# Attention and quantised feed-forward over 32 items: new orders on all engines, no loop, weight rounding on VectorE

### What is the reference?

```python
# cross attention: queries from layernorm(x), keys and values from both
xn, ln = layernorm(ctx, gm, bm), layernorm(_layernorm(x), gl, bl)
q  = ln @ Wq                                   # 512 -> 512, 8 heads of 64
kv = concatenate([xn, ln], axis=-2) @ Wkv      # 512 keys
attn = softmax(q / scale @ k.T)
x = x + tanh(g_xattn) * ((attn @ v) @ Wout)
# feed-forward with 8-bit activations and ternary weights
def bit_linear(x, w):      # act_quant: round(x * 127/max|x|) ; weight_quant: clip(round(w / mean|w|), -1, 1)
    return einsum(act_quant(x), weight_quant(w))
h = bit_linear(_layernorm(x), w1)              # 512 -> 2048
h = silu(depthwise_conv1d(h, conv_w, conv_b))  # 3 taps along the tokens
x = x + tanh(g_ffn) * bit_linear(h, w2)        # 2048 -> 512
```

### What does the change do?

All engines get new per-iteration orders, and `USES` follows TensorE's. The loop is gone: all 37 iterations are written out. f1(0), k(2), the last scores unit, first_units, probs_lo(5), x_moments and others move over the iteration border (t-3 becomes t-4, and so on). The projection weights are loaded, split and used one at a time instead of together at the end of iteration 0. The eight 128x4096 rounding passes (add_magic, take_magic), which GpSimd did in one stretch in iteration 2, are done by VectorE, in pieces in iterations 2 and 3. The transposes of the weights stand within iteration 3 and wait only for the banks that they take. The core of the diff; the orders of SyncE, TensorE and ScalarE, and most of VectorE's, are changed in the same manner:

```diff
 LAST = B + 5
-LOOP0, LOOP1 = 6, B - 2
-WEIGHTS = 3
...
         USES = [
+            ("d1", 0, 4, sig.dq1_ready, 1, 1), ("k", 2, 2, sig.k_lo, DT, 3), ("f1", 0, 4, sig.u_ready, FCH, 1),
             ("f1", 1, 4, sig.u_ready, FCH, 2), ("f1", 2, 4, sig.u_ready, FCH, 3), ("f1", 3, 4, sig.u_ready, FCH, 4),
-            ("ctxT", 0, 1, sig.zT_ready, 8, 2), ("f1", 4, 4, sig.u_ready, FCH, 5), ("ctxT", 1, 1, sig.zT_ready, 8, 4),
-            ("f1", 5, 4, sig.u_ready, FCH, 6), ("k", 3, 2, sig.k_lo, DT, 4), ("f1", 6, 4, sig.u_ready, FCH, 7),
-            ("v", 2, 2, sig.v_lo, KT, 3), ("q", 1, 2, sig.q_lo, 2, 2), ("v", 3, 2, sig.v_lo, KT, 4),
-            ("f2", 0, 5, sig.out_ready, TT, 1), ("xT", 0, 1, sig.zT_ready, 8, 6), ("xT", 1, 1, sig.zT_ready, 8, 8),
-            ("f1", 7, 4, sig.u_ready, FCH, 8), ("f2", 1, 5, sig.out_ready, TT, 2), ("v", 0, 1, sig.v_lo, KT, 1),
-            ("wo", 0, 3, sig.x1_ready, TT, 1), ("wo", 1, 3, sig.x1_ready, TT, 2), ("v", 1, 1, sig.v_lo, KT, 2),
-            ("q", 0, 1, sig.q_lo, 2, 1), ("amax", 0, 4, sig.am2_ready, 1, 1), ("k", 0, 1, sig.k_lo, DT, 1),
-            ("k", 1, 1, sig.k_lo, DT, 2), ("s2", 0, 4, sig.sc2_ready, 1, 1), ("d1", 0, 3, sig.dq1_ready, 1, 1),
-            ("k", 2, 1, sig.k_lo, DT, 3), ("f1", 0, 3, sig.u_ready, FCH, 1), ("pad", 29, None, None, 0, 0),
+            ("f1", 4, 4, sig.u_ready, FCH, 5), ("ctxT", 0, 1, sig.zT_ready, 8, 2), ("ctxT", 1, 1, sig.zT_ready, 8, 4),
+            ("v", 2, 2, sig.v_lo, KT, 3), ("f1", 5, 4, sig.u_ready, FCH, 6), ("k", 3, 2, sig.k_lo, DT, 4),
+            ("f2", 0, 5, sig.out_ready, TT, 1), ("q", 1, 2, sig.q_lo, 2, 2), ("f1", 6, 4, sig.u_ready, FCH, 7),
+            ("v", 3, 2, sig.v_lo, KT, 4), ("f1", 7, 4, sig.u_ready, FCH, 8), ("f2", 1, 5, sig.out_ready, TT, 2),
+            ("xT", 0, 1, sig.zT_ready, 8, 6), ("xT", 1, 1, sig.zT_ready, 8, 8), ("wo", 0, 3, sig.x1_ready, TT, 1),
+            ("wo", 1, 3, sig.x1_ready, TT, 2), ("v", 0, 1, sig.v_lo, KT, 1), ("v", 1, 1, sig.v_lo, KT, 2),
+            ("k", 0, 1, sig.k_lo, DT, 1), ("amax", 0, 4, sig.am2_ready, 1, 1), ("q", 0, 1, sig.q_lo, 2, 1),
+            ("s2", 0, 4, sig.sc2_ready, 1, 1), ("k", 1, 1, sig.k_lo, DT, 2), ("pad", 29, None, None, 0, 0),
         ]
         assert len(USES) % GEN == 0
         POS = {use[:2]: n for n, use in enumerate(USES)}
@@ -289,8 +292,11 @@
 
         def bank_free(b, use, part):
...
-        def iterations(eng, iteration, weights=None):
-
-
-            for t in range(0, LOOP0):
-                if weights:
-                    weights(t)
-                iteration(t, t % 2)
-            with eng.Fori(LOOP0, LOOP1, 2) as t:
-                iteration(t, 0)
-                iteration(t + 1, 1)
-            for t in range(LOOP1, LAST):
+        def iterations(eng, iteration):
+
+            for t in range(LAST):
                 iteration(t, t % 2)
...
-                if t == 0:
-                    pe.wait_ge(sig.const_ready, 1)
-                if t != WEIGHTS:
-                    return
+            def weight_transposes(t, used):
 
                 n = 0
-                for b in range(WEIGHTS):
-                    for use, part, lag, reader, per_row, count in USES:
-                        if lag is not None and b - lag >= 0:
-                            pe.wait_ge(reader, per_row * (b - lag) + count)
+                for d in range(GEN):
+                    if free := slot_free(t, used + d):
+                        pe.wait_ge(*free)
                 pe.wait_ge(sig.w_rounded, 2)
...
+            def projection_hi(i):
+
+                w, loaded = ((wkv_h, sig.wkv_loaded), (wq_h, sig.wq_loaded), (wo_h, sig.wo_loaded))[i]
+                act.wait_ge(loaded, 16)
+                nc.scalar.activation(w[:, :, :].rearrange("p c n -> p (c n)"), proj_part(i), ACT.Identity, scale=W_SC).then_inc(sig.proj_hi, 1)
...
+            def projection_lo(i):
+
+                wh, wl = ((wkv_h, wkv_l), (wq_h, wq_l), (wo_h, wo_l))[i]
+                dve.wait_ge(sig.proj_hi, i + 1)
+                nc.vector.scalar_tensor_tensor(wl[:, :, :].rearrange("p c n -> p (c n)"), proj_part(i), W_SC,
+                                               wh[:, :, :].rearrange("p c n -> p (c n)"), ALU.mult, ALU.subtract).then_inc(sig.proj_lo, 1)
+
+            def add_magic(i):
+
+                dve.wait_ge(sig.wscale_ready, i // 2 + 1)
+                nc.vector.tensor_scalar(w_parts[i], w_parts[i], wscale[:, i // 2:i // 2 + 1], MAGIC, ALU.mult, ALU.add).then_inc(sig.w_magic, 1)
+
+            def take_magic(i):
+                dve.wait_ge(sig.w_magic, i + 1)
+                nc.vector.tensor_scalar(w_parts[i], w_parts[i], -MAGIC, 1.0, ALU.add, ALU.mult).then_inc(sig.w_rounded, 1)
...
             def iteration(t, par):
+                if at(t, 0):
+                    constants()
+                if live(t, 3):
+                    sums_inverse(t - 3, 5)
+                if live(t, 4):
+                    first_cast(t - 4)
+                if live(t, 2):
+                    q_lo_(t - 2, 0)
+                if live(t, 1):
+                    x_moments(t - 1)
+                if at(t, 1):
+                    projection_lo(0)
+                if at(t, 1):
+                    projection_lo(1)
+                if live(t, 5):
+                    second_quant(t - 5, 0)
+                if live(t, 3):
+                    sums_inverse(t - 3, 6)
+                    scores_max(t - 3, 7)
+                if live(t, 2):
+                    k_lo_(t - 2, 1)
+                if live(t, 3):
+                    probs_lo(t - 3, 5)
+                if at(t, 3):
+                    add_magic(2)
                 if live(t, 4):
                     product(t - 4, 0)
-                if at(t, 3):
-                    weight_tiles()
+                if live(t, 2):
+                    k_lo_(t - 2, 2)
+                if live(t, 4):
+                    product(t - 4, 1)
                 if live(t, 5):
                     second_quant(t - 5, 1)
-                if live(t, 4):
-                    product(t - 4, 1)
+                    second_quant(t - 5, 2)
+                if live(t, 3):
+                    out_lo(t - 3, 1)
+                if live(t, 4):
                     product(t - 4, 2)
-                if live(t, 5):
-                    second_quant(t - 5, 2)
-                if live(t, 3):
-                    out_lo(t - 3, 1)
+                if live(t, 3):
                     sums_inverse(t - 3, 7)
                 if live(t, 4):
                     product(t - 4, 3)
+                if live(t, 2):
+                    scores_max(t - 2, 0)
...
-            def add_magic(i):
-
-                pool.wait_ge(sig.wscale_ready, i // 2 + 1)
-                nc.gpsimd.tensor_scalar(w_parts[i], w_parts[i], wscale[:, i // 2:i // 2 + 1], MAGIC, ALU.mult, ALU.add).then_inc(sig.w_magic, 1)
-
-            def take_magic(i):
-                pool.wait_ge(sig.w_magic, i + 1)
-                nc.gpsimd.tensor_scalar(w_parts[i], w_parts[i], -MAGIC, 1.0, ALU.add, ALU.mult).then_inc(sig.w_rounded, 1)
-
-            def weights(t):
-                if t != 2:
-                    return
-                for i in range(4):
-                    add_magic(i)
-                    take_magic(i)
...
             def iteration(t, par):
                 if live(t, 5):
+                    hidden_scaled(t - 5, 1)
                     hidden_scaled(t - 5, 2)
+                if live(t, 3):
+                    probs_lo_pool(t - 3, 6)
                 if live(t, 4):
                     middle_tap(t - 4, 0)
-                if live(t, 3):
-                    probs_lo_pool(t - 3, 6)
+                if live(t, 5):
+                    hidden_scaled(t - 5, 3)
+                if live(t, 1):
+                    x_deviation(t - 1)
                 if live(t, 4):
                     middle_tap(t - 4, 1)
                     middle_tap(t - 4, 2)
                     middle_tap(t - 4, 3)
-                if live(t, 5):
-                    hidden_scaled(t - 5, 3)
                 if live(t, 1):
                     kv_lo(t - 1, 0)
-                    kv_lo(t - 1, 1)
+                if live(t, 2):
+                    probs_lo_pool(t - 2, 1)
                 if live(t, 4):
                     middle_tap(t - 4, 4)
                     middle_tap(t - 4, 5)
-                if live(t, 2):
-                    probs_lo_pool(t - 2, 1)
-                if live(t, 1):
-                    kv_lo(t - 1, 2)
+                if live(t, 1):
+                    kv_lo(t - 1, 1)
                 if live(t, 4):
                     middle_tap(t - 4, 6)
                     middle_tap(t - 4, 7)
                 if live(t, 1):
+                    kv_lo(t - 1, 2)
                     kv_lo(t - 1, 3)
                 if live(t, 3):
                     x1_deviation(t - 3)
+                if live(t, 2):
+                    probs_lo_pool(t - 2, 4)
                 if live(t, 0):
                     ctx_deviation(t)
```

(233 more changed lines are left out.)

252 lines of the change are left out of this document (76 added, 176 removed).

### What does the profiler show before the change?

One profiled execution on the slowest core, in us unless ns is written; L12 is line 12 of the kernel. 1 busy time (PEld: TensorE's weight loads), 2 busy tenths in 40 slices (PEclk: granted clock), 3 DMA queues, 4 the chain that ended last, 5 costly groups with the idle time before them and its releaser, 6 DMA issues.

```text
span 2364.6 us, 46557 instructions
## 1 busy us (share of the span) xinstructions
PE 2053.6 (87%) x13896; PEld 1134.4 (48%) x13896; DVE 2124.4 (90%) x3595; ACT 1664.7 (70%) x3242; POOL 1262.9 (53%) x1264
## 2 busy tenths in 40 slices
PE   3599899999898999989899998989899899999755
PEld 1255454455454545455454545545454555554332
DVE  2278999999898999989899998989999899999987
ACT  4568777877677787777778677777877777777530
POOL 1624656455555544565555456555545655655455
PEclk9699999999999999999999999999999999999976
DMA  7145455544545554554555445455544545553330
GB/s 249 29 96 104 94 99 103 95 92 101 90 95 96 107 90 95 98 94 96 95 107 93 92 94 97 97 95 106 93 93 97 94 97 102 100 103 68 81 65 20
DMA packets 621773, 225.57 MB, mean 95 GB/s; under 512 B 584672, under 2 KB 584672, under 8 KB 621024
## 3 DMA queue, kind: packets, MB, share of 16 engines
q1 hardware_dynamic: 618928, 214.04, 47.3%
q10 hardware_dynamic: 2608, 8.39, 0.9%
HBM read 62.96 MB, written 16.78 MB: 34 GB/s over the span
## 4 chain that ended last, share of the span: by engine, by line
PE 44%; DVE 33%; issue 14%; POOL 3%; ACT 3%; DVEq 1%; DMA 1%; SPq 0%; POOLq 0%; ACTq 0%
PE gen L470 8%; PE gen L471 8%; PE gen L472 8%; DVE p_split L1077 7%; DVE late L1147 6%; PE gen L645 5%; PE gen L636 5%; DVE nmax L1062 4%; PE sim_ps L522 4%; DVE late L1141 3%; PE pv_ps L538 3%; DVE late L1132 3%; DVE late L1151 2%; DVE v_l L1089 1%; POOL late L1374 1%
## 5 line engine op out<-in xcount | busy, mean ns | idle before, releaser
L778 ACT ACTIVATE probs<-sim_ps,nmax 128x512 f32<-128x512 f32 x512 | 346.6, 682 | 189.0 <-DVE nmax L1062 183.2
L1357 POOL TENSOR_SCALAR late<-late,cw,cb 128x256 f32<-128x256 f32 x512 | 386.9, 766 | 131.7 <-DVE late L1141 98.8
L1380 POOL TENSOR_TENSOR kvT_l<-zT,kvT_h 128x512 f16<-128x512 f32 x128 | 171.3, 1339 | 471.2 <-ACT kvT_h L831 471.2
L790 ACT ACTIVATE p_split<-probs,rinv 128x512 f16<-128x512 f32 x320 | 213.8, 718 | 264.4 <-DVE rinv L1069 264.4
L1374 POOL TENSOR_TENSOR late<-late,sc 128x1024 f32<-128x1024 f32 x128 | 313.1, 2458 | 133.5 <-ACT sc L862 133.5
L636 PE MATMUL gen<-xqT,wT 128*128 128x256 bf16 x2048 | 283.1, 293 | 81.6 <-issue 72.7
L1062 DVE TENSOR_REDUCE nmax<-sim_ps 128x2 f32<-128x1024 f32 x256 | 310.6, 1213 | 46.9 <-PE sim_ps L522 45.8
L1077 DVE SCALAR_TENSOR_TENSOR p_split<-probs,rinv,p_split 128x512 f16<-128x512 f32 x320 | 327.3, 1063 | 1.1 <-ACT p_split L790 1.1
L645 PE MATMUL gen<-wT,late 128*128 128x512 bf16 x1024 | 253.1, 387 | 33.2 <-DVE late L1132 21.1
L636 PEld LDWEIGHTS gen<-xqT,wT 128*128 128x128 bf16 x2048 | 205.6, 105 | 153.6 <-issue 103.3
L1147 DVE SCALAR_TENSOR_TENSOR late<-late,cw 128x256 f32<-128x256 f32 x512 | 260.5, 548 | 0.0
(11 more groups left out here) (131 smaller groups left out, 4584.9 us busy)
## 6 DMA issues: line engine op xcount, KB each, us to landing
cin<-in_ctx SPq DMA_DIRECT2D x32, 512.0 KB, 3.7
xin<-in_x SPq DMA_DIRECT2D x32, 512.0 KB, 4.1
late<-in_x SPq DMA_DIRECT2D x32, 512.0 KB, 4.2
out<-late SPq DMA_DIRECT2D x64, 256.0 KB, 2.0
pT<-p_split SPq DMA_TRANSPOSE x512, 3.2
late<-in_L_ffn_w ACTq DMA_DIRECT2D x1, 4096.0 KB, 19.1
wT<-in_L_xattn_Wkv SPq DMA_DIRECT2D x1, 2048.0 KB, 12.0
late<-in_L_ffn_w ACTq DMA_DIRECT2D x1, 2048.0 KB, 8.3
```

Source lines behind the costliest of these rows:

```text
L778: nc.scalar.activation(probs[:, s % 2, h, :], sim_ps[:, s % SIMS, h, :], ACT.Exp, bias=nmax[:, s % 2, h:h + 1], scale=1.0, accum_out=psums ...
L1357: nc.gpsimd.tensor_scalar(y[:, c, :], u[:, j % 4, c % 2, 1:S + 1], cw[:, c, 1:2], cb[:, c:c + 1], ALU.mult, ALU.add) \
```

### What were the times without the change?

| | before |
|---|---|
| median of 3 runs (lowest to highest) | 2374.59 us (2370.26 to 2375.68) |
| the profiled execution | 2366.4 us |
| its span | 2364.6 us |
| busy: PE / DVE / ACT / POOL | 2053.6 / 2124.4 / 1664.7 / 1262.9 us |
| chain that ended last | PE 44%, DVE 33%, "issue" 14%, POOL 3%, ACT 3% |
| L1077 DVE low halves of the probabilities | 320 x 1063 ns |
| L1132 DVE quantising of the hidden units | 128 x 1365 ns |
| L1147, L1151 DVE outer taps | 512 x 548 ns, 512 x 501 ns |

### Faster or slower?

Change in run time: -4.3%.

The kernel after takes 2272.72 us (median of 4 runs, 2272.29 to 2277.18) against 2375.14 us before on the same chip; the ratio is 0.9574, 95% interval 0.9552 to 0.9596: 102 us faster. Its profiled execution has a span of 2270.5 us, 94 us less than before.

What follows compares the result with a forecast made beforehand. VectorE was taken to bound the kernel, with TensorE close behind. About 35 us for the loop, 95 for the orders and 20 for the fill, with the drain hardly changed, took 2374.6 us to about 2225, range 2160 to 2300 us.

Steps and rivals of the forecast that it cites:

- The floor of 61 to 62 us given for TensorE: TensorE, each item: 64 us busy, part of it at a reduced clock, so its floor is near 61 to 62 us.
- The loop, 35 us: Loop border: costs under 2 us per item; removing it saves 24 items times 1.5 us, about 35 us.
- The orders, 95 us by 3 us per item: Every item: new orders keep GpSimd's work beside VectorE's PSUM reads; period about 65 us, 3 us times 32, about 95 us.
- The stretch: VectorE's L1077, L1132 and taps: lengthened by an estimated 8 us per item, of which perhaps 3 us can be won.
- The drain, 2 us at most: End of the run: hardly changes; first chunks of hidden units come slightly later, 2 us at most.
- The fill, 20 us: Start, two iterations: eight rounding passes move from GpSimd to VectorE's idle time, 22 us of work there; 20 us less expected.
- The risk named: Five shared PSUM banks: TensorE and VectorE wait for each other, period 71 us, about 2400 us; chance of slower 0.08.

### Why was the prediction right in its direction and 48 us too low?

The forecast was 2225 us, 150 less than before; measured were 2272.7 us, 102 less. It added three terms, one for the loop, one for the new orders in every item, and one for the fill, which is the time until the pipeline runs full. The time of an item is the distance between two marks that VectorE sets once per item; a usual item is one of the many alike.

**What bounds the kernel.** The reading that VectorE bounds it, stretched by GpSimd, and that TensorE stands close behind was right. With GpSimd's long instructions cut away, in the kernel before with its loop written out, VectorE's busy time per item fell from 67.0 to 57.7 us and the item from 68.0 to 60.5, all of it TensorE. The floor of 61 to 62 us given for TensorE was one microsecond too high.

**The loop, 35 us.** Alone, in the kernel before, writing the loop out took the time from 2363.7 to 2331.3 us, 32 us. TensorE's 72.7 us of gaps at the borders were indeed mostly hidden. But the sum took this term to be the same beside the new orders, and it is not. With the loop put back into the kernel after, it took 2203.8 us: there, writing it out costs 63 us. This is the step that failed: adding the terms. With the loop kept, the new orders and the fill are worth 160 us, where the forecast had 115; written out, 66.

**The orders, 95 us by 3 us per item.** The size per item was right: in straight-line code the usual item went from 68.0 to 64.8 us. The stretch, the time by which GpSimd's work lengthens VectorE's instructions, was given as 8 us per item, 3 of them to be won; it measured 9.3 us and fell to 5.0. VectorE's idle time per item grew from 1.0 to 2.0 us, so the gain is less stretch and not fewer waits. That the item came out at the forecast 65 us is in part luck: 4.3 us of stretch were won and not 3, but one lost race between the two engines keeps the item 4.3 us above the 60.5 us that it took where that race was won, which is less than the forecast's floor. As a term of the sum it was too large: orders and fill together brought the ratio from 0.985 to 0.957, 66 us, about 54 of them the orders'. This term has most of the 48 us. Eight slow items in the kernel after take back 22 us; the drain, the time in which the pipeline runs empty, takes about 7; and the run whose items were 68.0 us was 13 us slower than its kernel's median, so the gain per item may be nearer 2.8 us. In two of the episodes of slow items the start shows: SyncE's issue of a transposing DMA took 2.1 and 3.1 us in place of 1.2, and VectorE waited 1.3 and 1.7 us for a store from the residual buffer, which it had not done in the items around:

```profile
819.57 1.41 DVE L1128 SCALAR_TENSOR_TENSOR late<-gen,gx,late 128x512 f32<-128x512 f32 x2 [1.28 <-DMA out<-late]
```

What slowed the issues is open.

**The drain, 2 us at most.** From the mark of the fourth last item to the end the kernel after takes 190.3 us where before it was 183.7, 6.6 more. Without GpSimd's long work the new orders are 7.6 us longer there than the old ones (158.4 against 150.8), so this is the orders' own cost where few items are in work, and not stretch.

**The fill, 20 us.** It ended 12.3 us earlier. The eight rounding passes cost VectorE 18.5 us (4 of 2346 ns and 4 of 2284) where 22 were forecast. Put back on GpSimd alone, they made the first item 19.0 us later, 5.1 of which the next item gave back. So the move was sized well; by the difference of 19.0 and 12.3 us the rest of the new fill lost some of it, which no run tests.

**The main cause of what was measured** is that the new orders let VectorE and GpSimd clash less in every item: 62.9 us of VectorE's time in place of 67.0, and with it 64.8 us per item in place of 68.0. That is about 54 of the 102 us; writing out the loop has 32 of them with the old orders, and the fill 12. And the main reason that it is not more is one clash that stays. In the straight-line kernel every usual item has VectorE's low halves of one scores unit blocked behind GpSimd's of the next, then TensorE waits 2.2 us and runs 3.4 us at a granted clock of 0.50. With one wait added that makes GpSimd come second, still in straight-line code, the kernel took 2205.9 us, 0.934 of before in place of 0.957. With the loop put back, VectorE wins the same race in every item without the border, 60.5 us each, and this outweighs the border's own price of 2.0 to 2.3 us; that is why the looped kernel was faster. The risk named, that TensorE and VectorE would wait for each other at the PSUM banks, did happen, 2.2 us per item, but as the tail of that clash and within a shorter item.

### What carries over to other kernels?

Where two engines block each other for whole instructions, a straight-line pipeline can settle into one alignment and repeat it, as here in 20 of 31 items; compare the instruction pairs of a fast and a slow item and look for a start that a tenth of a microsecond decides. Here one wait that fixed the winner was worth 55 us. And terms read from one schedule do not add up beside another: the same removal of a loop was worth 32 us with the old orders and cost 63 us with the new ones.

### What did the runs show of the hardware?

- In the straight-line kernel TensorE's wait of 2.2 us was followed by 3.4 us at half the clock in every usual item. With the loop put back, seven items had a wait of 2.15 to 2.17 us at the same place and kept 1.00, so the wait alone does not decide it. Items in which TensorE had no such wait (60.5 us) also kept 1.00.
- The block works both ways: GpSimd's 128x1024 subtraction took 2.15 us when it came first and 2.70 us when VectorE did, and VectorE's 128x512 instruction took 0.74 us clean and 2.61 us when it started 0.09 us after GpSimd's.
- The border of the loop cost little: with the race won, an item took 62.5 or 62.8 us with the border in it and 60.5 us without, although TensorE stood 6 us per pass without a visible releaser there in the kernel before.
